# Wide self attention of a decoder in tiles of a head pair, with PE and ACT handing over one head at a time

## What was changed

A tile is now two heads of a pair and 128 queries: 128 tiles. Each head's scores contract its own 64 rows, without the zeros. VectorE takes the minimum of the negated scores, so the negation of the maximum is gone. The two heads of a tile have one accumulator bank each for their transposes (ps_t), and PE and ACT hand these over head by head. The value products are spread over the four tiles of the next group. Query, key and value projections, the output and the transposes back share one bank (ps_f). The value copies move from ACT to DVE. The residual sum and the norm of a batch run inside the stage, during the next batch. The stage's weights are loaded during the block before it, and those of the cross attention during the stage. All loops are unrolled.

```diff
-def wide_self_attention(c, tag, wq, wk, wv, wo, OT):
+def wide_self_attention(c, tag, weights, early):
...
-        KZ = c.sb(f"{tag}_KZ", [P, 2, 2, S], F32, own)
-        PR = c.sb(f"{tag}_PR", [P, 2, QT, S], F32, own)
+        K = c.sb(f"{tag}_K", [P, 2, S], F32, own)
+        PR = c.sb(f"{tag}_PR", [P, RING, 2, S], F32, own)
...
+                def values(g):
+                    shared_bank_free(pe, ("v", g))
+                    for kt in range(QT):
+                        mm = nc.tensor.matmul(c.ps_f[:, kt * P:(kt + 1) * P], columns(g)[:, kt * P:(kt + 1) * P],
+                                              WV[:, weight(g)], start=True, stop=True)
+                    mm.then_inc(s_v, 1)
+
+                def score(n):
...
+                    if n >= 2:
+                        pe.wait_ge(biased, 2 * (n - 1))
+                    for e in range(2):
+                        mm = nc.tensor.matmul(c.ps_s[:, 2 * (n % 2) + e, :], Q[half(e), g % 2, qt * P:(qt + 1) * P],
+                                              K[half(e), g % 2, :], start=True, stop=True)
+                    mm.then_inc(scores, 1)
+
+                def turn(n, e):
+                    pe.wait_ge(normed, 2 * n + e + 1)
+                    if n:
+                        pe.wait_ge(taken, 2 * (n - 1) + e + 1)
+                    for kt in range(QT):
+                        mm = nc.tensor.transpose(c.ps_t[:, e, kt * P:(kt + 1) * P],
+                                                 PR[:, n % RING, e, kt * P:(kt + 1) * P], c.ident[:, :])
+                    mm.then_inc(turned, 1)
+
+                def weigh(g, kt):
...
+                    for e in range(2):
+                        mm = nc.tensor.matmul(c.ps_v[half(e), :], VB[:, g % 2, kt, half(e)], PT[:, g % 2, e, kt, :],
+                                              start=(kt == 0), stop=(kt == QT - 1))
...
+                for n in range(TILES):
+                    g, qt = divmod(n, QT)
+                    b, p = divmod(g, PAIRS)
+                    turn(n, 0)
+                    turn(n, 1)
+                    if n + LEAD < TILES:
+                        score(n + LEAD)
+                    if g:
+                        weigh(g - 1, qt)
+                    if qt == 0 and g + 2 < GS:
+                        queries(g + 2)
+                    if qt == 1 and g + 2 < GS:
+                        keys(g + 2)
+                    if qt == 2:
+                        values(g)
+                    if qt == 3 and b and p == 1:
+                        output(b - 1)
+                    if qt == 3 and b and p == 3:
+                        back(b - 1)
...
+                for n in range(TILES):
...
+                    for e in range(2):
+                        take(n, e)
+                        if n + 2 < TILES:
+                            exp(n + 2, e)
+                    if qt == 0 and g + 2 < GS:
+                        queries_out(g + 2)
...
+                def norm(n):
+                    dve.wait_ge(exped, 2 * n + 2)
+                    nc.vector.reciprocal(RDEN[:, n % 2, :], DEN[:, n % RING, :]).then_inc(inverted, 1)
+                    dve.wait_ge(inverted, n + 1)
+                    for e in range(2):
+                        nc.vector.tensor_scalar(PR[:, n % RING, e, :], PR[:, n % RING, e, :], RDEN[:, n % 2, e:e + 1], None,
+                                                ALU.mult).then_inc(normed, 1)
...
+                for n in range(TILES):
...
+                    if qt == 0 and g >= 2:
+                        take_heads(g - 2)
+                    if n + 2 < H:
+                        head_bias(n + 2)
+                    if n + 2 < TILES:
+                        bias(n + 2)
+                    if n + 1 < TILES:
+                        norm(n + 1)
+                    if qt == 1 and g + 2 < GS:
+                        keys_out(g + 2)
+                    if qt == 2:
+                        values_out(g)
+                    if b and p == 2 and qt == 0:
+                        residual(b - 1)
+                    if b and p == 2 and qt == 2:
+                        apply(b - 1)
```

More of the change, by code:

```diff
@@ L1323, in narrow_cross_attention, with __init__, load @@
         narrow_cross(c, tag, own, QX, KX, VB, scratch, s_qx)
-def wide_self_attention(c, tag, wq, wk, wv, wo, OT):
+class WideSelfWeights:
+    def __init__(self, c, tag, ctx):
+        self.WQ, self.WK, self.WV = (c.sb(f"{tag}_W{n}", [P, H * HD64], F32, ctx) for n in "qkv")
+        self.WO = c.sb(f"{tag}_Wo", [P, PAIRS, P], F32, ctx)
+        self.loaded = c.sem(f"{tag}_w")
+    def load(self, sp, wq, wk, wv, wo):
+        for dst, src in ((self.WQ, wq), (self.WK, wk), (self.WV, wv)):
+            sp.dma_start(dst[:, :], src).then_inc(self.loaded, 16)
+        sp.dma_start(self.WO[:, :, :], wo.rearrange("(g p) n -> p g n", p=P)).then_inc(self.loaded, 16)
@@ L1335, in wide_self_attention @@
+def wide_self_attention(c, tag, weights, early):
     nc = c.nc
     SPAN = 2 * S - P
-    TM = QT * H
+    GS = B * PAIRS
+    TILES = GS * QT
+    RING = 3
+    LEAD = 3
+    WQ, WK, WV, WO, s_w = weights.WQ, weights.WK, weights.WV, weights.WO, weights.loaded
     with ExitStack() as own:
-        WQ, WK, WV = (c.sb(f"{tag}_W{n}", [P, H * HD64], F32, own) for n in "qkv")
-        WO = c.sb(f"{tag}_Wo", [P, PAIRS, P], F32, own)
         BH = c.sb(f"{tag}_BH", [P, H, SPAN], F32, own)
-        XB = c.sb(f"{tag}_XB", [P, S], F32, own)
-        VB = c.sb(f"{tag}_VB", [P, QT, H * HD64], F32, own)
+        DI = c.sb(f"{tag}_DI", [P, SPAN], mybir.dt.int32, own)
+        D = c.sb(f"{tag}_D", [P, SPAN], F32, own)
+        VB = c.sb(f"{tag}_VB", [P, 2, QT, P], F32, own)
@@ L1359, in wide_self_attention @@
[L1359 to L1389, removed]
+        CT = c.sb(f"{tag}_CT", [P, PAIRS, S], F32, own)
+        NM = c.sb(f"{tag}_NM", [P, RING, 2], F32, own)
+        DEN = c.sb(f"{tag}_DEN", [P, RING, 2], F32, own)
+        RDEN = c.sb(f"{tag}_RDEN", [P, 2, 2], F32, own)
+        ST = c.sb(f"{tag}_ST", [P, QT, 6], F32, own)
+        MV = c.sb(f"{tag}_MV", [P, QT, 2], F32, own)
@@ new lines, in wide_self_attention @@
+        RS = c.sb(f"{tag}_RS", [P, QT], F32, own)
+        (s_iota, s_dist, s_bias, s_q, s_k, s_v, s_qout, s_kout, s_vout, s_sum, scores, biased, exped, inverted, normed,
+         turned, taken, products, heads_out, s_o, s_stat, s_stats, s_rstd, s_n, s_back, s_xt) = (
+            c.sem(f"{tag}_{n}") for n in
+            ("iota", "dist", "bias", "q", "k", "v", "qout", "kout", "vout", "sum", "scores", "biased", "exped", "inverted",
+             "normed", "turned", "taken", "products", "heads_out", "o", "stat", "stats", "rstd", "n", "back", "xt"))
@@ new lines, in half, with shared_uses @@
+        def half(e):
+            return slice(e * HD64, (e + 1) * HD64)
+        def shared_uses():
+            order = [("k", 1)]
+            for g in range(GS):
+                b, p = divmod(g, PAIRS)
+                if g + 2 < GS:
+                    order += [("q", g + 2), ("k", g + 2)]
+                order.append(("v", g))
+                if p == 1 and b:
+                    order.append(("o", b - 1))
+                if p == 3 and b:
+                    order.append(("x", b - 1))
+            order += [("o", B - 1), ("x", B - 1)]
+            return dict(zip(order[1:], order))
@@ new lines, in wide_self_attention, with shared_bank_free, bank_q, bank_k @@
+        user_before = shared_uses()
+        def shared_bank_free(pe, use):
+            if use in user_before:
+                kind, n = user_before[use]
+                emptied = {"q": s_qout, "k": s_kout, "v": s_vout, "o": s_sum, "x": s_xt}[kind]
+                pe.wait_ge(emptied, n + 1)
+        first_q = {0: c.ps_t[:, 0, :], 1: c.ps_v[:, :]}
+        first_k = {0: c.ps_t[:, 1, :]}
+        def bank_q(g):
+            return first_q.get(g, c.ps_f[:, :])
+        def bank_k(g):
+            return first_k.get(g, c.ps_f[:, :])
@@ L1393, in _ @@
             def _(sp):
[L1394 to L1396 removed]
+                early(sp)
             @block.gpsimd
             def _(pool):
[L1400 to L1401 removed]
@@ L1402, in _ @@
-                nc.gpsimd.memset(KZ[:, :, :, :], 0.0).then_inc(s_zero, 1)
+                nc.gpsimd.iota(DI[:, :], pattern=[[-1, SPAN]], base=S - P, channel_multiplier=1).then_inc(s_iota, 1)
+                for b in range(B):
+                    pool.wait_ge(s_stats, b + 1)
+                    nc.gpsimd.tensor_scalar(RS[:, :], MV[:, :, 1], EPS, None, ALU.add).then_inc(s_rstd, 1)
+                    pool.wait_ge(s_rstd, 2 * b + 1)
+                    nc.gpsimd.tensor_tensor(RS[:, :], RS[:, :], c.neghalf[:, :], ALU.pow).then_inc(s_rstd, 1)
@@ L1404, in _ @@
             @block.tensor
             def _(pe):
-                pe.wait_ge(s_w, 16 * 4)
[L1408 to L1486, removed]
-                            if before and qt == 0:
-                                weigh(*pair_before(b, p))
-                            if before and qt == 3:
```

(258 more changed lines are left out.)

63 lines of the change are left out of this document (3 added, 60 removed).

## The program it belongs to

```python
def _L1_attn_ref(x, ...):            # x: (4, 512, 128), after a layer norm with gamma and beta
    q, k, v = heads(x @ Wq), heads(x @ Wk), heads(x @ Wv)        # (4, 16, 512, 64)
    scores = q @ k^T / 8 + head_scalars[h] * -abs(i - j)
    attn = softmax(scores, axis=-1)
    return merge(attn @ v) @ Wo                                  # (4, 512, 128)

x = _layernorm(x + _L1_attn_ref(x, ...))
```

## The kernel as it stood

| what | value |
|---|---|
| time, median of 3 runs | 2261.15 us (2250.92 to 2261.45) |
| the profiled execution | 2264.42 us, span 2262.7 us |
| busy in the span | PE 1789.8 us (79%), DVE 1384.7 (61%), ACT 1031.9 (46%) |
| first and last score product of the stage | begin at 1251.6 and 1847.0 us |
| wait for the stage's weights (L1415 behind the load of d_Wo) | 10.5 us |
| busy time of the normalising block behind the stage, one operation after another (L951, L1011, L847, L850, L860, L867, L962, L986) | 4.0 + 2.7 + 3.5 + 1.5 + 4.1 + 4.4 + 4.5 + 2.4 = 27.1 us |

### Profiler output for the unedited kernel

How to read it: one execution, slowest core, us unless ns; L and a number is a source line. 1 busy time by engine, 2 the same in 40 slices (tenths; PEclk the granted TensorE clock), 3 DMA queues, 4 the chain that set the end, 5 groups by cost and what they waited for, 6 DMA issues and landing times. The chain is left out here.

```text
span 2262.7 us, 33628 instructions
## 1 busy us (share of the span) xinstructions
PE 1789.8 (79%) x9718; PEld 1007.4 (45%) x9718; DVE 1384.7 (61%) x4754; ACT 1031.9 (46%) x1970; POOL 155.7 (7%) x281
## 2 busy tenths in 40 slices
PE   4188885584249567789994999999999987997997
PEld 2144443353113222467773444444444444665664
DVE  7388885565448456433335777777777764774445
ACT  3288881362006345533331555666666543332221
POOL 2000003001000000100002000000000001330000
PEclk7599996696659788889996999999999998998999
DMA  1543200520540330010001000000000010000000
GB/s 57 80 46 37 30 0 11 76 29 7 84 56 2 42 35 8 3 38 20 19 10 38 1 1 1 1 1 1 0 0 1 1 38 3 1 1 22 19 17 26
DMA packets 57636, 48.74 MB, mean 22 GB/s; under 512 B 12691, under 2 KB 53047, under 8 KB 57527
## 3 DMA queue, kind: packets, MB, share of 16 engines
q1 hardware_dynamic: 57527, 47.45, 13.2%
HBM read 38.30 MB, written 8.91 MB: 21 GB/s over the span
## 5 line engine op out<-in xcount | busy, mean ns | idle before, releaser
L1434 PE MATMUL ps_s<-d_KZ,d_Q 128*128 128x512 f32 x512 | 265.4, 601 | 16.2 <-issue 6.8
L1582 ACT ACTIVATE d_PR<-d_PR,d_NM 128x512 f32<-128x512 f32 x256 | 184.7, 721 | 190.1 <-DVE d_NM L1513 189.7
L557 DVE TENSOR_REDUCE c_NM<-ps_t 128x1 f32<-128x512 f32 x256 | 169.9, 688 | 100.1 <-PE ps_t L437 98.4
L1509 DVE CUSTOM_DVE_ANT_0 d_PR<-ps_s,d_BH 128x512 f32<-128x512 f32 x256 | 176.2, 688 | 61.4 <-PE ps_t L1442 44.7
L437 PE MATMUL ps_t<-KX,QX 96*128 (+1 forms) x256 | 107.8, 426 | 107.1 <-DVE c_IB L575 46.6
L2301 DVE SCALAR_TENSOR_TENSOR X<-ps_t,GATE,X 128x128 f32<-128x128 f32 x272 | 76.7, 344 | 185.5 <-PE ps_t L2226 185.5
L619 ACT ACTIVATE c_PT<-ps_s 128x1024 f32<-128x1024 f32 x128 | 130.3, 1023 | 129.6 <-PE ps_s L460 127.6
L1442 PEld LDWEIGHTS ps_t<-ident,d_PR 128*128 128x128 f32 x1024 | 121.3, 141 | 150.7 <-issue 132.5
L1589 ACT ACTIVATE d_PT<-ps_t 128x512 f32<-128x512 f32 x256 | 149.6, 585 | 50.7 <-PE ps_t L1442 49.0
L762 ACT ACTIVATE a_PR<-a_PR,a_NM 128x128 f32<-128x128 f32 (+3 forms) x256 | 129.8, 555 | 77.7 <-DVE a_NM L743 77.7
L1442 PE MATMUL ps_t<-ident,d_PR 128*128 128x128 f32 x1024 | 156.5, 275 | 10.0 <-ACT d_PT L1589 8.1
(11 more groups left out here) (330 smaller groups left out, 3142.5 us busy)
## 6 DMA issues: line engine op xcount, KB each, us to landing
QX<-split_parts SPq DMA_DIRECT2D x108, 128.0 KB
KX<-split_parts SPq DMA_DIRECT2D x72, 128.0 KB
f_W<-in_L_ffn_w SPq DMA_DIRECT2D x16, 256.0 KB, 3.1
split_parts<-a_PARTS SPq DMA_DIRECT2D x8, 384.0 KB, 10.3
split_parts<-c_PARTS SPq DMA_DIRECT2D x8, 384.0 KB, 10.8
g_W<-in_L_ffn_w SPq DMA_DIRECT2D x24, 128.0 KB, 2.3
split_parts<-b_PARTS SPq DMA_DIRECT2D x4, 384.0 KB, 10.7
X<-in_x SPq DMA_DIRECT2D x4, 256.0 KB
```

Of the source, the lines that this page charges most:

```text
L557: nc.vector.tensor_reduce(NM[:, qt, j:j + 1], c.ps_t[:, i % 2, :], AX.X, ALU.max, negate=True).then_inc(maxed, 1)
L1434: nc.tensor.matmul(c.ps_s[:, qt % 2, :], Q[:, p % 2, qt * P:(qt + 1) * P], KZ[:, p % 2, i % 2, :], start=True, stop=True).then_inc(scores, 1)
L1509: nc.vector.tensor_tensor_reduce(out=PR[:, h % 2, qt, :], in0=c.ps_s[:, qt % 2, :], in1=BH[:, h, S - P - qt * P:2 * S - P - qt * P], scale ...
L1582: nc.scalar.activation(PR[:, h % 2, qt, :], PR[:, h % 2, qt, :], ACT.Exp, bias=NM[:, h % 2, qt:qt + 1], accum_out=DEN[:, h % 2, qt:qt + 1] ...
```

## On the chip

The kernel now needs 4.4% less time.

| | before | changed |
|---|---|---|
| time, median | 2261.3 us (2250.92 to 2267.72) | 2161.69 us (2154.7 to 2163.98) |
| ratio, 95% interval | | 0.9558 (0.9516 to 0.9601) |
| span of the profiled execution | 2262.7 us | 2160.4 us |
| last product of the experts ahead (L2226, now L2283) begins | 1204.3 us | 1207.6 us |
| first bias addition of the stage begins | 1253.6 us | 1249.0 us |

The kernel is faster by 99.6 us. The table splits the 102.3 us between the two spans: from the experts to the first addition 49.3 us before and 41.4 after, so 7.9 gained; from the first addition to the last transpose 598.2 and 506.2, so 92.0 gained; from there to the next stage 23.3 and 20.3, 3.0 gained; 2.7 gained behind that, and 3.3 lost ahead of it all, both in code that the change doesn't touch.

What follows compares the result with a forecast made beforehand. TensorE was taken to bound the wide self attention. 89 us less in that stage and 20 us from normalising inside it and earlier weight loads gave 2261 - 109, about 2150 us, range 2100 to 2210.

Steps and rivals of the forecast that it cites:

- TensorE bounds the stage: Wide self attention, about 1251 to 1853 us: TensorE is the limit, busy 96.14 us in 1500 to 1600 us.
- the two heads' scores would overlap: Score products of the wide self attention: run side by side, their 512 passes, 265.4 us busy, become 256.
- The time of the stage: Wide self attention: 512 us after the change, 89 less.
- the stream: TensorE's matmul passes in the wide self attention: from 1,280 passes, 554 us, to 1,024 passes, 443 us.
- the gaps: TensorE's time between passes in the wide self attention: 47 us, taken to stay after the change.
- the waits of VectorE's copies: VectorE's copies wait for TensorE at two tiles of each group: 0.7 us a group, 22 us added.
- VectorE would not become the limit: A tile of two heads in the wide self attention: VectorE needs about 3.1 us against TensorE's 3.5.
- The estimate of 20 us outside the stage: Normalising inside the stage and loading weights earlier: saves 20 us more, of 27 and 10.5 us.
- The way to a slower kernel: Wide self attention: 64-row products do not overlap and TensorE's clock drops; kernel about 2320 us; chance of slower 0.04.
- The lower clock: TensorE waiting for hand-overs in the wide self attention gets 0.81 of its clock: 554 us become some 680.

## Looking back

### Why the prediction was right

The main cause is that the two heads of a tile contract different halves of TensorE's rows, and their score products run side by side. The score matmuls are as many as before, 512, and the time for which they hold TensorE, from the start of each block to that of the next, fell from 220 to 136 us (their busy time, overlapping ends included, from 265.4 to 145.0). With all 128 rows contracted for each head, and nothing else altered, the kernel went from 2161.7 back to 2236.1 us; with 64 rows, but the same 64 for both heads, to 2263.7 us, no faster than before the change. Inside the stage the former alone costs 75.3 of the 92.0 us. So it is the different rows that count, not the shorter contraction. The Trainium skill says the same in "TensorE: Matmul & The Clock Gate", section "Why this matters for your kernels", of small contractions: a single one takes as long as a full one, and the gain is that several run at once. The runs here agree, with 1.06 us for four matmuls on different rows, 1.91 on the same rows and 1.81 over all rows.

Point by point:

- That TensorE bounds the stage, before and after, was right: it was busy for 568.88 of 600 us and then for 499.13 of 507.
- That the two heads' scores would overlap, so that half of their passes disappear, was right. A pass, one stream of 512 columns, takes 0.43 us. A block of four score matmuls holds TensorE for 1.91 us on the same rows and for 1.06 on different ones; the difference of 0.85 us is two passes of 0.43.
- The time of the stage was forecast as 512 us, 89 less, and measured as 506.2, 92.0 less. That it came so close is luck: two terms were wrong by some 60 us each and made up for each other.
- The first was the stream, counted as 1,024 passes, 443 us, with nothing for the changes between whole-array and divided blocks; TensorE was busy for 499 us. Eight transposes, four scores and four value matmuls hold it for 3.09 us, where the six passes that the forecast counts for them would take 2.58. That is 0.51 us on each of 128 tiles, an estimate of 65 us. With it the 443 become 508, of which some 11 us, the last value products and output, lie behind the stage.
- The second was the gaps, carried over as 47 us, with 22 more for the waits of VectorE's copies; TensorE was idle for 8 us. Already in the kernel before only 31 of the 47 were idle. And a gap of the old order is not a constant of the stage: in the new order there is other work, a quarter of the value products, between the scores and the next transposes. With the value products put back into one block of sixteen, TensorE's idle time in the stage rose from 8 to 25 us, its busy time fell by 11, and the stage took 6.3 us longer.
- That VectorE would not become the limit was right: it was busy for 358.71 of 507 us.
- The estimate of 20 us outside the stage was too large: 10.9 us can be ascribed to the change, 7.9 ahead of the stage and 3.0 between it and the next. Another 2.7 came behind that and 3.3 were lost ahead of it all, in code that is the same in both. Ahead of the stage, the weights are loaded during the norms, but on the queue in front of gamma and beta, and by the timeline the norms wait for these: they start after 9.99 us of idle time instead of 2.80. Behind it, only the last batch's norm is left, but its whole output product, 64 short matmuls, now comes after the last heads and takes 7.4 us, where before one head pair's 1.1 us was left.
- The way to a slower kernel, without overlap of the 64-row products, was half right: on the same rows they do not overlap, and the kernel then loses its whole gain. The lower clock that was put beside it did not come: in the stage the full clock was granted, 1.00, the upper of its two levels.
- The hand-over by heads, which the change is named after, carries little: with one hand-over for both heads the stage took 4.5 us longer and the kernel 2169.4 us, which can't be told from the 2161.7.

The new order accounts for the rest. With scores over all 128 rows the kernel is still 30 us faster than before. Inside the stage 16.7 us are left: TensorE's idle time is down from 31 to 1 us, and its busy time up from 567 to 580, which fits the changes between blocks that it now makes more often. Another 9.2 us are left between the experts and the next stage. Which part of the new order removes the idle time was tested only for the hand-over and for the spread value products. Side-by-side scores in the old order, one head at a time, were not tried, since there the two heads' products do not follow each other.

### What to carry to other kernels

When a contraction is half of the array's rows, put two independent ones on different rows, one right behind the other; padding with zeros keeps them apart just as well but runs them one after the other. Count the blocks as well as the passes: each change between a full and a divided array costs, so short divided blocks gain less than half. Here the scores of a tile, 1.72 us, fell by 0.66 and not by 0.86. Take the price of a block from the starts on the timeline, since the busy times of lines include ends that overlap the next block. And when one engine's idle time is carried over into a forecast, ask which wait it was and whether the new order still has it.

### What the hardware showed beside

Changing between whole-array and divided blocks has a price, and most of it can be read from two runs that differ only in it. With scores over 128 rows the eight transposes ahead of them held TensorE for 0.87 us; with scores over 64 rows, overlapping or not, for 0.97. The block of scores on the same 64 rows took 1.91 us against 1.81 for the same number of instructions over 128 rows. That is 0.2 us a tile or 26 us on 128 tiles, and the stages of the two kernels differ by 23.7 us. The 1.81 us are themselves 0.09 above four passes of 0.43: the block behind them, the value products, uses two column halves.

The weight loads (PEld) show the change. First the kernel with scores over 128 rows, then the changed one:

```profile
1502.38 0.30 PEld L1463 LDWEIGHTS ps_s<-d_K,d_Q 128*128 128x128 f32 x2
1502.49 1.88 PE L1463 MATMUL ps_s<-d_K,d_Q 128*128 128x512 f32 x4
...
1503.94 0.30 PEld L1463 LDWEIGHTS ps_s<-d_K,d_Q 64*128 64x128 f32 x4 [0.17 <-issue]
1503.94 1.13 PE L1463 MATMUL ps_s<-d_K,d_Q 64*128 64x512 f32 x4
```

Behind whole-array transposes, the weights of a whole-array score block start to load 0.11 us ahead of its first matmul, during the transposes; those of a 64-row block start together with it. The Trainium skill, "TensorEngine Tiling (Array Packing)", section "Tiling Modes", says that a change of the tiling mode drains the engine. The trace agrees: nothing of the new block starts early, and these runs put the price at 0.1 to 0.2 us for each change.
